# Moving the second layer's hop chain, splitting output-projection units by tile, and shifting banks and side loads in a two-layer graph transformer

### Which function is being tuned?

```python
# layer 0: masked 16-head attention over the graph, plus a linear-attention branch, plus a quantised FFN
q2, k2, v2 = (q@wiq.T+biq), (k@wik.T+bik), (v@wiv.T+biv)        # units q2, k2, v2
attn = softmax(einsum('hnd,hmd->hnm', q2, k2)*scale + mask)     # scores, exps, normalise, probs
x = x + (attn@v2)@wo.T + bo + mix(xn) ; x = x + ffn(layernorm(x))   # attend, wo
# layer 1
xn = layernorm(x)
gnn = x1 = xn @ W1 + b1                                         # unit g1, 384 x 512
for k in range(4):                                              # the four hops
    alpha = tanh(gnn[col]@Wi[k] + gnn[row]@Wj[k] + bg[k])
    gnn = gnn + segment_sum(norm[:,None]*alpha*gnn[row], col)
q, k, v = softmax(xn@Wq+bq), softmax(xn@Wk+bk), xn@Wv+bv        # units q, k, v, per head
context = k.T @ v ; y = (q@context) * D_inv + q                 # 16 heads
x = x + concat([x1, gnn]) + y @ Wp + bp                         # units wp
x = x + top2_moe(layernorm(x))                                  # units e1, e2
```

### Which lines change?

The four hops are started and ended earlier: each hop_dot, hop_row, hop_msg and, except in the first two hops, hop_sum stands after an earlier unit, and the last hop's sum leaves the wp units for the units of v. The multiplication by the counts goes from GpSimd to VectorE as a step of its own, hop_mul. The spread rows and all hop sums use banks of the next group in place of banks 6 and 7 (the first three sums did so before). Three wp units are computed in parts of tiles, with context, y and transpose_y between the parts. In the attention of the first layer one q2 unit is taken before the first head's probs, VectorE waits for the high part of q2 and k2 by halves of the partitions, some banks of the last heads' scores and transposes change, and unit wo 5 is computed in two halves, of which only the second waits for the last head. Loads of side rows are issued at other units.

```diff
@@ -135,6 +135,7 @@
     steps.append(("exps", 0))
     steps.append(("normalise", 0))
     unit("k2", 1)
+    unit("q2", 2)
     for h in range(H0):
         steps.append(("probs", h))
         if h + 1 < H0:
@@ -145,7 +146,7 @@
         if odd:
             steps.append(("scores", h + 2))
             unit("k2", h // 2 + 2)
-        elif h // 2 + 2 < KD:
+        elif h and h // 2 + 2 < KD:
             unit("q2", h // 2 + 2)
         if h >= 12:
 
@@ -189,17 +190,19 @@
     def ends(name, c, *tiles):
         return [("soft_end", name, c, t) for t in tiles]
 
-    after = {1: [("hop_dot", 0)], 3: [("hop_row", 0)], 4: [("hop_msg", 0), *exps("q", 0, 0)],
-             5: [*exps("q", 0, 1), *ends("q", 0, 0)], 6: [("hop_sum", 0), *exps("q", 0, 2), *ends("q", 0, 1)],
-             7: [*ends("q", 0, 2), ("hop_dot", 1)], 8: [*exps("k", 0, 0)],
-             9: [("hop_row", 1), *exps("k", 0, 1), *ends("k", 0, 0)],
-             10: [("queries", 0), ("hop_msg", 1), *exps("k", 0, 2), *ends("k", 0, 1)],
-             11: [("queries", 1), *ends("k", 0, 2), ("hop_sum", 1)], 13: [("hop_dot", 2)], 14: [("context", 0)],
-             15: [("hop_row", 2)], 16: [("hop_msg", 2), *exps("q", 1, 0), ("y", 0, 0)],
-             17: [*exps("q", 1, 1), *ends("q", 1, 0), ("y", 0, 2)],
-             18: [*exps("q", 1, 2), *ends("q", 1, 1), ("hop_sum", 2)], 19: [("transpose_y", 0), *ends("q", 1, 2)],
-             20: [*exps("k", 1, 0), ("transpose_y", 1), ("hop_dot", 3)], 21: [("queries", 2), *exps("k", 1, 1), *ends("k", 1, 0)],
-             22: [("hop_row", 3), *exps("k", 1, 2), *ends("k", 1, 1)], 23: [("queries", 3), *ends("k", 1, 2), ("hop_msg", 3)]}
+    after = {1: [("hop_dot", 0)], 3: [("hop_row", 0), ("hop_mul", 0)], 4: [("hop_msg", 0), *exps("q", 0, 0)],
+             5: [*exps("q", 0, 1), *ends("q", 0, 0)], 6: [("hop_sum", 0), *exps("q", 0, 2), *ends("q", 0, 1), ("hop_dot", 1)],
+             7: ends("q", 0, 2), 8: [("hop_row", 1), *exps("k", 0, 0), ("hop_mul", 1)],
+             9: [("hop_msg", 1), *exps("k", 0, 1), *ends("k", 0, 0)],
+             10: [("queries", 0), *exps("k", 0, 2), *ends("k", 0, 1)],
+             11: [("hop_sum", 1), ("queries", 1), *ends("k", 0, 2)], 12: [("hop_dot", 2)],
+             14: [("context", 0), ("hop_row", 2), ("hop_mul", 2)], 15: [("hop_msg", 2), ("y", 0, 0)],
+             16: [("y", 0, 2), *exps("q", 1, 0), ("hop_sum", 2)],
+             17: [*exps("q", 1, 1), *ends("q", 1, 0), ("transpose_y", 0), ("hop_dot", 3)],
+             18: [*exps("q", 1, 2), *ends("q", 1, 1)],
+             19: [("transpose_y", 1), *ends("q", 1, 2), ("hop_row", 3), ("hop_mul", 3)], 20: [("hop_msg", 3), *exps("k", 1, 0)],
+             21: [("queries", 2), *exps("k", 1, 1), *ends("k", 1, 0)], 22: [*exps("k", 1, 2), *ends("k", 1, 1), ("hop_sum", 3)],
+             23: [("queries", 3), *ends("k", 1, 2)]}
     n = 0
     for c in range(2):
         for name in ("q", "k", "v"):
@@ -209,12 +212,12 @@
                 steps.extend(after.get(n, []))
 
     run("wp", 0, 1)
+    steps.extend([("part", 0, 1, "wp", 4), ("context", 1)])
     run("wp", 4, 5)
-    steps.append(("context", 1))
+    steps.extend([("y", 1, 0), ("part", 0, 2, "wp", 1), ("y", 1, 2)])
     run("wp", 1, 2)
-    steps.append(("y", 1, 0))
+    steps.extend([("part", 0, 1, "wp", 5), ("transpose_y", 2), ("part", 1, 2, "wp", 5), ("transpose_y", 3)])
     run("wp", 5, 6)
-    steps.extend([("y", 1, 2), ("hop_sum", 3), ("transpose_y", 2), ("transpose_y", 3)])
     run("wp", 2, 4)
     run("wp", 6, 7)
     steps.append(("gate_weights",))
@@ -279,6 +282,9 @@
     return by_tile(name, i) and (name, i) != ("wo", 12 - TILED)
 
 
+IN_PARTS = {("wp", 4): 1, ("wp", 1): 2, ("wp", 5): 2}
+
+
 def plan_banks():
 
     uses, fulls, where = [0] * 8, [0] * 8, {}
@@ -348,14 +354,14 @@
                 product(f"mixo.{j}", 6 + j % 2)
         elif kind == "scores":
             for t in range(NT):
-                product(f"scores.{s[1]}.{t}", (5, 7, 4)[t] if s[1] == 1 else (2, 3, 6 if s[1] < H0 - 2 else 2)[t])
+                product(f"scores.{s[1]}.{t}", (5, 7, 4)[t] if s[1] == 1 else (2, 3, 6 if s[1] < H0 - 2 else 5)[t])
         elif kind == "probs":
             for m in range(NT):
-                product(f"pT.{s[1]}.{m}", (4, 5, 1 if s[1] < H0 - 3 else 4 if s[1] < H0 - 2 else 2)[m])
+                product(f"pT.{s[1]}.{m}", ((4, 5, 1) if s[1] < H0 - 4 else (1, 4, 5) if s[1] < H0 - 3 else (4, 2, 5))[m])
         elif kind == "attend":
             product(f"attend.{s[1]}", 7)
         elif kind == "ffn_mean":
-            product(f"w_sum.{s[1]}", 7)
+            product(f"w_sum.{s[1]}", 7 - 4 * s[1])
         elif kind == "in_T":
             product(f"xqT.{s[1]}", 6 + s[1] % 2)
         elif kind == "ffn_h":
@@ -369,11 +375,11 @@
             for b in range(2):
                 product(f"xn3.{s[1]}.{b}", 6 + b)
         elif kind == "hop_row":
-            product(f"ai.{s[1]}", 6)
+            product(f"ai.{s[1]}", 3 * (group % 2) + 2)
         elif kind == "hop_sum":
             for t in range(NT):
 
-                product(f"hop.{s[1]}.{t}", 3 * (group % 2) + t if s[1] < HOPS - 1 else 6 + t % 2)
+                product(f"hop.{s[1]}.{t}", 3 * (group % 2) + t)
         elif kind == "context":
             for b in range(2):
                 product(f"context.{s[1]}.{b}", 6 + b)
@@ -709,12 +715,13 @@
 
                         wait_unit(sp, "q2", 7)
                         sp.dma_start(base1[:], x_in.rearrange("(t p) d -> p t d", p=P)).then_inc(x_landed, 16)
+                    if (name, i) == ("g1", 1):
                         load_row("wg0", lambda: wait_emptied(sp, "v2.1.2"))
-                    if (name, i) == ("wo", 5):
+                    if (name, i) == ("wo", 8):
                         o, n = ROWS["ffn_b2"]
                         for t in range(NT):
                             sp.dma_start(base2[:, t], rows[o:o + n].partition_broadcast(P)).then_inc(b2_landed, 16)
-                    if (name, i) == ("wo", 3):
+                    if (name, i) == ("wo", 4):
                         wait_unit(sp, "k2", 7)
                         sp.dma_start(w2r[:], w2_in).then_inc(ffn_landed[1], 16)
                     if (name, i) == ("g1", 3):
@@ -723,11 +730,11 @@
                         load_row("wg1", lambda: wait_emptied(sp, "g1.0.2"))
                     if (name, i) == ("v", 1):
                         load_row("bv", lambda: sp.wait_ge(aij_ready, 1))
-                    if (name, i) == ("k", 4):
+                    if (name, i) == ("q", 5):
                         load_row("wg2", lambda: wait_emptied(sp, "k.0.2"))
                     if (name, i) == ("k", 5):
                         load_row("bqk1", lambda: sp.wait_ge(aij_ready, 2))
-                    if (name, i) == ("v", 5):
+                    if (name, i) == ("k", 7):
                         load_row("wg3", lambda: sp.wait_ge(aij_ready, 3))
                     if (name, i) == ("e1", 3):
 
@@ -818,10 +825,6 @@
                     link(pool.tensor_tensor(rstd[:, t:t + 1], var[:, t:t + 1], minus_half[:, 0:1], ALU.pow))
                     pool.tensor_scalar(shift[:, 1, t:t + 1], mv[:, t, 0:1], rstd[:, t:t + 1], -1.0, ALU.mult,
                                        ALU.mult).then_inc(ln_rstd, 1)
-                if s[0] == "hop_msg":
-
-                    wait_emptied(pool, f"ai.{s[1]}")
-                    pool.tensor_tensor(msg[:], msg[:], count[:], ALU.mult).then_inc(msg_f, 1)
                 if s[0] == "unit" and s[2] == "k2":
 
                     wait_emptied(pool, f"k2.{s[3]}")
@@ -1412,9 +1415,9 @@
                     if name in ("v1", "q1", "k1"):
                         chunk_lo(name, i, f"{name}.{i}", COLS[name] + i)
                     if name in ("q2", "k2"):
-                        hi[0] += 2
-                        dve.wait_ge(act_hi, hi[0])
                         for r in range(2):
+                            hi[0] += 1
+                            dve.wait_ge(act_hi, hi[0])
                             own, other = slice(64 * r, 64 * r + 64), slice(64 - 64 * r, 128 - 64 * r)
                             src, high, low = ((qcat[own, i % 2, r], qcat[other, i % 2, r]) if name == "q2" else
                                               (kcat[own, r, 0], kcat[own, r, 1])), None, None
@@ -1652,9 +1655,11 @@
                                                           accum_out=aij[:, j, t:t + 1]))
                     noted()
                     dve.tensor_scalar(aij[:, 1], aij[:, 1], tiny_sb[:, 4 + n:5 + n], None, ALU.add).then_inc(aij_ready, 1)
+                if kind == "hop_mul":
+                    wait_emptied(dve, f"ai.{s[1]}")
+                    dve.tensor_tensor(msg[:], msg[:], count[:], ALU.mult).then_inc(msg_f, 1)
                 if kind == "hop_msg":
                     n = s[1]
-                    wait_emptied(dve, f"ai.{n}")
                     dve.wait_ge(msg_f, n + 1)
                     lo_part(msg2[:, 1], msg[:], msg2[:, 0]).then_inc(msg_ready, 1)
```

(17 more changed lines are left out.)

### What does the profiler show before the change?

How to read it: one execution, slowest core, us unless ns; L and a number is a source line. 1 busy time by engine, 2 the same in 40 slices (tenths; PEclk the granted TensorE clock), 3 DMA queues, 4 the chain that set the end, 5 groups by cost and what they waited for, 6 DMA issues and landing times. The chain is left out here.

```text
span 834.3 us, 11514 instructions
## 1 busy us (share of the span) xinstructions
PE 787.3 (94%) x4268; PEld 691.1 (83%) x4270; DVE 587.2 (70%) x1238; ACT 383.8 (46%) x798; POOL 61.9 (7%) x90
## 2 busy tenths in 40 slices
PE   5999999999999999998996799999998999999998
PEld 5888888899999899986883588788777878999886
DVE  8989879465546788886698767777786576766231
ACT  5312123363435676664577445574565123465220
POOL 2000000000000000001102212011001022000000
PEclk9999999999999999999999899999999999999999
DMA  5512133433333232169834357233223236334340
GB/s 198 182 58 74 51 125 103 133 119 103 102 127 118 95 89 95 45 229 300 238 131 99 101 149 202 94 120 124 83 77 120 73 104 152 102 133 146 126 139 38
DMA packets 28775, 102.17 MB, mean 122 GB/s; under 512 B 3736, under 2 KB 3864, under 8 KB 28464
## 3 DMA queue, kind: packets, MB, share of 16 engines
q1 hardware_dynamic: 24784, 86.76, 30.3%
q0 software_dynamic: 3936, 14.68, 8.2%
HBM read 91.99 MB, written 1.57 MB: 112 GB/s over the span
## 5 line engine op out<-in xcount | busy, mean ns | idle before, releaser
L1172 DVE TENSOR_TENSOR w_lo<-raw,w_hi 128x1024 fp32r<-128x1024 f32 x140 | 173.3, 1245 | 78.9 <-ACT w_hi L889 78.1
L889 ACT ACTIVATE w_hi<-raw 128x1024 fp32r<-128x1024 f32 x140 | 147.2, 1057 | 118.5 <-PE bank L1922 90.5
L1874 PE MATMUL bank<-xn1T,w_hi 128*128 128x384 f32 x448 | 115.2, 338 | 0.1
L1922 PE MATMUL bank<-w_hi,xn3T 128*128 128x512 f32 x288 | 94.9, 402 | 0.0
L1874 PEld LDWEIGHTS bank<-xn1T,w_hi 128*128 128x128 f32 x448 | 80.0, 188 | 1.2 <-issue 0.3
L1874 PE MATMUL bank<-xn1T,w_lo 128*128 128x384 f32 x224 | 75.0, 335 | 0.0
L1874 PE MATMUL bank<-xn4T,w_hi 128*128 128x384 f32 x256 | 65.2, 335 | 0.4 <-DVE xn4T L1163 0.4
L1922 PEld LDWEIGHTS bank<-w_hi,xn3T 128*128 128x128 f32 x288 | 55.6, 193 | 11.5
L1922 PE MATMUL bank<-w_lo,xn3T 128*128 128x512 f32 x144 | 57.2, 397 | 0.0
L1874 PEld LDWEIGHTS bank<-xn4T,w_hi 128*128 128x128 f32 x256 | 46.1, 188 | 0.6 <-DVE w_lo L1172 0.6
L1874 PE MATMUL bank<-xn4T,w_lo 128*128 128x384 f32 x128 | 42.8, 335 | 0.0
(11 more groups left out here) (352 smaller groups left out, 1697.7 us busy)
## 6 DMA issues: line engine op xcount, KB each, us to landing
raw<-weights SPq DMA_DIRECT2D x140, 512.0 KB, 3.3
row_sb<-rows SPq DMA_DIRECT2D x6, 512.0 KB, 5.8
kcat<-kcat POOLq DMA_DIRECT2D x16, 192.0 KB, 3.0
base<-rows POOLq DMA_DIRECT2D x6, 512.0 KB, 11.7
w2r<-w_in SPq DMA_DIRECT2D x1, 2048.0 KB, 8.8
w1r<-w_in POOLq DMA_DIRECT2D x1, 2048.0 KB, 8.6
x_sb<-x_in SPq DMA_DIRECT2D x3, 512.0 KB, 4.5
row_sb<-rows SPq DMA_DIRECT2D x6, 256.0 KB, 5.0
```

What stands on the lines that cost most here:

```text
L889: act.activation(w_hi[:, u % RING], raw[:, u % RAW], ACT.Copy).then_inc(hi_split, 1)
L1172: dve.tensor_tensor(w_lo[:, u % RING], raw[:, u % RAW], f(w_hi[:, u % RING]), ALU.subtract).then_inc(unit_split, 1)
L1874: last = pe.matmul(out_of(pr)[:, 0:N], w[pa][:, slot, k * P:(k + 1) * P], TT[src][:, pb, k], start=(k == 0 and m == 0), stop=(k == KD - 1 ...
L1922: last = pe.matmul(out_of(pr)[:], tile[:, pa, k, ts], w[pb][:, at_, j * HALF:(j + 1) * HALF], start=(kk == 0 and j == 0 and m == 0 and nam ...
```

### How fast was the old version?

| quantity | value |
|---|---|
| time, median of 3 runs | 834.68 us |
| profiled execution: its own time / its span | 836.04 / 834.3 us |
| TensorE matmul busy | 787.3 us (94%) |
| VectorE busy | 587.2 us (70%) |
| ScalarE busy | 383.8 us (46%) |
| GpSimd busy | 61.9 us (7%) |
| mean granted TensorE clock | 0.988 |
| moved by DMA | 102.17 MB, mean 122 GB/s |

### What happened to the run time?

The changed kernel takes 813.12 us (median of four runs, 812.29 to 813.54) against 834.58 us before (832.09 to 837.38).

The account below looks back on a forecast made before the run. The prediction took TensorE, busy for 94% of the span, to bound the kernel. It summed 9.5 us from the second layer, 2.5 us from the attention and nothing from side loads to 12 us: 822.5 us, range 816 to 831 us.

Parts of the forecast that it names:

- TensorE bounds the kernel: Whole kernel: TensorE is busy for 94% of the span, so time is won only where it idles or runs below full clock.
- The four waits that the prediction listed: Second layer: TensorE's idle stretches of 2.06, 1.37, 0.80 and 2.53 us, together 6.8 us.
- Second layer, "say 9.5 of 11.9 us": Second layer: 6.8 us of idle stretches and 5.1 us of lost clock, of which 9.5 us were expected back.
- The discount: Second layer: most, not all, of the 11.9 us was expected back, say 9.5 us.
- Attention, 2.5 us: Attention: wo unit in halves and earlier q2 return about 2.5 us of waits for row maxima, last head's output and smaller ones.
- VectorE has slack: VectorE: it gets four multiplications more, but has slack at 70% busy.
- The way to a slower end: Second layer hop sums: three new bank waits with clock loss cost 11 us, old ones halve; about 840 us; slower by over 1%: 0.06.
- The side loads I price at nothing: Loads of side rows issued at other units: expected to gain nothing.

Follow-up runs that it names:

- e1: Not a run: the first unit of the experts in the kernel; its first matmul begins at 692.3 us before the change and 669.8 us after.

### Why was the prediction wrong in size and right in direction?

**The main cause.** In the second layer TensorE is fed without a break from its first unit (g1) to the end of the output projection (wp): the new places and banks of the hops and the parts of wp units leave none of the seven waits of before, nor the low clock behind three of them. That is some 16 of the 21.5 us. With only the attention's part of the change the kernel took 829.15 against 835.61 us (ratio 0.9934, where the whole change has 0.9741). The traces agree: from g1 to the first unit of the experts (e1) TensorE needs 219.4 us before, 218.5 us with the attention's part alone, and 203.6 to 204.0 us in all five kernels that keep the places, banks and parts of the second layer. Three pieces were put back singly. With only the last hop late again the kernel took 820.95 us, 0.79% of the time before above the change (213.3 us from g1 to e1), since v's evacuation then stands behind the hop's message on VectorE. With whole wp units it took 818.42 us, 0.52% above it with intervals that overlap a little (209.7 us from g1 to e1). With the second and third hop at their old places, but in the new banks, it took 827.84 us, 1.5% above it (218.5 us), through other waits than the kernel before has. These can't be added up, since they share waits. Of the moved loads of side rows in this layer two were never put back; no wait of TensorE or VectorE there ended on a transfer in the kernel before, so nothing in its trace points at them.

**TensorE bounds the kernel, and its waits with the clock behind them are what can be won: right.** The four waits that the prediction listed (2.06, 1.37, 0.80 and 2.53 us) are gone from the trace, and so are the three falls of the clock behind them.

**Second layer, "say 9.5 of 11.9 us": the term that missed by most.** It gave 15.4 us between g1 and e1 in the profiles, about 16 us by times. The discount was not needed, as nothing replaced the old waits. And the sum put at nothing three waits of the same kind, of 0.25 us at a hop's sum and of 0.87 and 1.00 us among the wp units. The kernel before shows them as two totals of waits and a line of the timeline:

```profile
PE bank L1767 <- DVE msg L1163: 0.3, 1, 0.3
PE bank L1775 <- DVE g L1667: 0.9, 1, 0.9
669.34 0.92 PE L1775 MATMUL bank<-ident,qf 128*128 128x128 f32 x6 [1.00 <-DVE yT L1163]
```

With these the waits are 8.9 us. A wait also costs more than its row says: matmuls in series overlap, those of 512 columns are shown as 0.389 us long but start every 0.227 us, so that a wait counted from the shown end adds 0.16 us. By this estimate seven of them make 1.1 us. 8.9 + 1.1 + three times 1.7 us of clock are 15.1 us, against the 15.4 us measured. This account was made after the result.

**Attention, 2.5 us: the term that was most wrong for its size.** It gave 7 us by the trace and 5.5 us by times. The prediction expected the 2.5 us from the wo unit in halves and the earlier q2 unit, and had no term for VectorE's wait by halves or for the last heads' banks. The wo unit in halves did its share by the trace, though it was not put back alone: the wait of 1.26 us for the last head is gone, and from the last head's weighted sum to the first weight mean it takes 1.6 us in place of 3.0. Three pieces were mis-sized.

First, the steady heads, counted from 0. They showed two waits of 0.16 and 0.17 us per pair, which look like nothing. Timeline of TensorE before and after, at the first of the two:

```profile
289.55 1.15 PE L1775 MATMUL bank<-ident,prob 128*128 128x128 f32 x9
290.86 0.58 PE L1874 MATMUL bank<-q1T,w_hi 128*128 128x384 f32 x2 [0.16 <-DVE kcat L1422]
```

```profile
307.20 1.15 PE L1780 MATMUL bank<-ident,prob 128*128 128x128 f32 x9
308.10 0.60 PE L1881 MATMUL bank<-q1T,w_hi 128*128 128x384 f32 x2
```

From the transposes to the unit behind them it is 1.31 us before and 0.90 us after: the row says 0.16 us, the wait costs 0.41 us, as without it the unit starts 0.25 us before the shown end of the transposes. The other, behind the next transposes, costs 0.21 us. With VectorE waiting for both halves again, the heads lost 0.6 us per pair: the eight heads from 2 to 10 took 66.1 us as before the change, and 63.7 us in every kernel with the wait by halves. The Trainium skill, page "TensorE: Matmul & The Clock Gate", section "Step-by-step: what each phase is for", says that in a series the drain of one matmul overlaps the next one, and that an isolated matmul can't hide its drain. The trace agrees, with 0.335 us shown for a matmul of 384 columns that starts every 0.173 us in series.

Second, the last heads. Heads 14 and 15, counted from 0, had their third tile of scores in the bank of the first, and so waited for themselves. From head 12's weighted sum to head 13's it takes 9.7 us in the two kernels with the old banks and 7.7 us with the new ones (8.4 us in one), so the new banks of scores and transposes give back some 1.9 us there; the total with the old banks (814.95 us) doesn't tell the two apart. The prediction had read those rows as waits for the row maxima alone. From head 11 to head 12 the profiles show 15.9 us before and 12.3 us after, but the other kernels whose heads have the code of the change take 12.4 to 16.1 us there, so what these heads gave of the 7 us is not settled.

Third, the earlier q2 unit returned nothing that the traces can tell, against the forecast. It removes two waits of the kernel before and leaves the next scores, which it covered there, to wait longer. TensorE before (first two lines) and after:

```profile
270.65 0.87 PE L1775 MATMUL bank<-ident,prob 128*128 128x128 f32 x6 [0.83 <-DVE prob L1547]
272.94 0.90 PE L1775 MATMUL bank<-ident,prob 128*128 128x128 f32 x3 [1.41 <-DVE kcat L1422]
278.07 2.26 PE L1976 MATMUL bank<-kcat,qcat 128*128 128x384 f32 x6 [3.69 <-issue]
```

The first head's sum starts at 280.1 us before and after. After, the granted clock is 0.59 from 280 to 285 us, and head 2's sum starts at 297.5 us there, against 296.2 us before; in the nine kernels with the earlier unit it starts between 295.5 and 297.8 us.

**"VectorE has slack" for the multiplications: right.** With them on GpSimd the kernel took 812.0 us (ratio 0.9705, its interval overlapping the change's), and g1 to e1 was the same 204.0 us. A multiplication takes 2.68 us there and 1.36 us on VectorE, and both fit under a unit. The Trainium skill, page "GPSIMD Engine Reference", section 4.1 "Engine selection", calls GpSimd about half as fast for operations with two inputs; these two numbers agree.

**The way to a slower end: it didn't occur.** The hop sums in the next group's banks were to make units wait for their evacuation. No such wait is in the changed kernel's trace; with the multiplications on GpSimd there is one, of 0.24 us. In the kernel with the second and third hop at their old places in the new banks (827.84 us) new waits on the banks of the spread rows did appear, 3.6 and 3.7 us long, so a danger of this kind was real: the second hop's row one unit later meets k's softmax in its bank.

**"The side loads I price at nothing": not settled.** With three of them at their old places the kernel took 813.84 us, inside the noise of the change; the other two were not put back.

### What carries over to other kernels?

When an engine is busy for over 90%, list its waits one by one, add the overlap that a series of matmuls loses at every break, and add the clock that falls behind the longer ones; made after the result, that sum is 15.1 us here where 15.4 us were measured. Then ask of each wait what stands ahead of its releaser in that engine's queue: by times, moving the last hop ahead of the evacuation was worth 6.6 us, and cutting the covering units by tiles about 4 us. A bank and a place in the order have to be chosen together: here a new bank at the old place made a wait of 3.6 us. The new places with the old banks were not run.

### What did the hardware show that was not expected?

The clock doesn't fall behind every wait of the same length. The kernel before waits 2.06 us at 541 us and has 0.83 of the clock in the 10 us window there. The kernel with the attention's part alone has the same wait of 2.06 us, and its window shows 1.00:

```profile
535.00:545.00 10.00, 7.92 (x39) 6.20 (x40) 6.39 (x11) 10.00 (x40) 3.15 (x1) 1.00 0.30 105
545.00:555.00 10.00, 10.00 (x46) 8.27 (x45) 9.01 (x15) 4.47 (x8) 0.00 (x0) 1.00 0.30 107
...
630.00:640.00 10.00, 9.52 (x54) 8.46 (x55) 6.33 (x12) 4.38 (x9) 0.00 (x0) 0.83 0.49 159
```

So a fall of the clock behind such a wait comes in one trace and not in another. Nor does a clock that stays up always save time. From the transposes behind this wait to the next hop's sum it takes 7.49 us in both traces (541.48 to 548.97 us, and 535.48 to 542.97 us): at full clock TensorE waits 0.88 and 0.72 us on the way, where the kernel before waits 0.25 us. Behind the wait for y of 1.37 us, where again only the kernel before loses clock, it is otherwise: to the end of the next wait it takes 33.6 us there and 32.0 us with the attention's part alone. The Trainium skill, page "TensorE: Matmul & The Clock Gate", section "What's actually happening", says that the same kernel runs a different number of matmuls at the low clock at its start from run to run. These two traces show such a difference in the middle of a kernel, between two kernels whose second layer is the same.
